# Slot loads ahead of the waits, no idle products, and two PSUM banks in turn, in a chain of graph layers

**Profiler page.** One profiled execution on the slowest core, in us unless ns is written; L12 is line 12 of the kernel. 1 busy time (PEld: TensorE's weight loads), 2 busy tenths in 40 slices (PEclk: granted clock), 3 DMA queues, 4 the chain that ended last, 5 costly groups with the idle time before them and its releaser, 6 DMA issues. The chain is left out here.

```text
span 5908.4 us, 131057 instructions
## 1 busy us (share of the span) xinstructions
PE 5160.3 (87%) x39618; PEld 4678.8 (79%) x39619; DVE 3534.8 (60%) x6596; ACT 2912.5 (49%) x7204; POOL 3630.3 (61%) x3226
## 2 busy tenths in 40 slices
PE   3999999879997777776999799988999599999998
PEld 2888888779997777776999789977888477777776
DVE  4555555467775555554333588875778355666655
ACT  0555555512222555554444488885777244444443
POOL 3444444167775544443777677857666477777773
PEclk9999999989998887888999899999999799999999
DMA  1444444445555554554555444444445222222222
GB/s 32 164 162 162 165 163 162 166 150 204 196 202 171 169 170 164 175 176 142 172 174 175 122 145 141 149 118 135 153 153 153 58 70 71 70 73 70 70 75 56
DMA packets 287989, 812.17 MB, mean 137 GB/s; under 512 B 89636, under 2 KB 90820, under 8 KB 265446
## 3 DMA queue, kind: packets, MB, share of 16 engines
q1 hardware_dynamic: 184998, 691.40, 32.4%
q0 software_dynamic: 102848, 119.09, 9.8%
HBM read 467.70 MB, written 340.81 MB: 137 GB/s over the span
## 5 line engine op out<-in xcount | busy, mean ns | idle before, releaser
L686 PE MATMUL ps_all<-arena 128*128 x22400 | 2803.8, 285 | 493.6 <-issue 413.6
L686 PEld LDWEIGHTS ps_all<-arena 128*128 128x128 f32 x22400 | 2733.6, 202 | 629.0 <-issue 623.0
L636 POOL DMA_INDIRECT arena<-n_t,ix_now x800 | 922.1, 1153 | 669.5 <-issue 287.6
L636 POOL DMA_INDIRECT arena<-y_t,ix_now x800 | 893.1, 1116 | 366.7 <-issue 246.5
L657 DVE TENSOR_TENSOR arena<-iota,window 128x2048 f32<-128x2048 f32 x402 | 914.5, 2287 | 180.9 <-ACT bytes L1511 174.7
L636 POOL DMA_INDIRECT arena<-x_rows,ix_now x400 | 470.1, 1175 | 537.8 <-PE ps_all L686 416.5
L978 ACT ACTIVATE arena<-bytes 128x2048 f32<-128x2048 uint8 x300 | 567.1, 1905 | 348.7 <-PE ps_all L686 185.1
L1888 POOL DMA_INDIRECT store_a<-x_t,ix_now x400 | 467.2, 1168 | 188.8 <-issue 120.0
L1888 POOL DMA_INDIRECT store_a<-x_t,ix_dst x400 | 461.4, 1154 | 136.2 <-issue 136.2
L636 POOL DMA_INDIRECT arena<-x_t,ix_now x400 | 401.7, 1004 | 228.9 <-issue 119.6
L1413 PEld LDWEIGHTS ps_all<-w,tp 128*128 128x128 f32 x4000 | 478.4, 192 | 74.0 <-issue 73.2
(11 more groups left out here) (188 smaller groups left out, 8100.1 us busy)
## 6 DMA issues: line engine op xcount, KB each, us to landing
bytes<-hot_d SPq DMA_DIRECT2D x150, 512.0 KB
x_t<-store_a SPq DMA_DIRECT2D x150, 512.0 KB
load_b<-x_t SPq DMA_DIRECT2D x150, 512.0 KB
s_t<-store_a SPq DMA_DIRECT2D x50, 1024.0 KB
n_t<-store_b SPq DMA_DIRECT2D x50, 1024.0 KB
load_a<-s_t SPq DMA_DIRECT2D x50, 1024.0 KB
y_t<-store_b SPq DMA_DIRECT2D x100, 512.0 KB
load_a<-x_cols SPq DMA_DIRECT2D x50, 512.0 KB
```

The lines of the kernel that those rows point to most:

```text
L636: pool.indirect_dma_start(out=slot_rows(at, W, pitch), out_offset=None, in_=table, in_offset=bass.IndirectOffsetOnAxis(ap=ix_now[:, at:at ...
L686: last = pe.matmul(out(j, 2) if wide else out(j, 1), hot_matrices(at, j // GT)[:, k, j % GT, :], both(rows) if wide else rows, start=(k == ...
```

**Starting point.**

| | before |
|---|---|
| median of 3 runs (lowest, highest) | 5896.24 us (5880.76, 5913.06) |
| profiled execution's own time; its span | 5910.19 us; 5908.4 us |
| mean granted clock of TensorE | 0.947 |
| busy share: TensorE, weight loads, VectorE, ScalarE, GpSimd | 87%, 79%, 60%, 49%, 61% |

**Reference program.**

```python
x = layernorm(x + sage(x))     # three SAGE layers, 64 -> 128 -> 128 -> 64
x = layernorm(x + gcn(x))      # two convolutions
x = layernorm(x + gin(x))
x = layernorm(x + mpnn(x))     # edge MLP, sums by col, update MLP

def _sage_layer(h, src, dst, deg, w_self, w_neigh, b):
    h_neigh = segment_sum(h[src], dst, num_segments=N) / deg[:, None]
    return relu(h @ w_self + h_neigh @ w_neigh + b)

def gcn_conv(x, W, b, src, dst, N):         # s, d: the edges and one loop for each node
    norm = dis[s] * dis[d]                  # dis = rsqrt(degree)
    return segment_sum(norm[:, None] * (x @ W)[s], d, num_segments=N) + b
```

**Change tried.** The loading of slot numbers is taken out of `sums` and put in `places_of`; each pass calls it at a point ahead of the waits of the group that uses the numbers. `stay_warm`, which in the second convolution multiplied the identity by itself 9 times ahead of and 9 times behind one group's sums in each block, into a bank that nothing reads, is gone. In `Sage2`, `Gcn1` and `Gcn2` group `q` now has two banks, `q` and `q + 6`, used by even and odd blocks, so that the wait is for the reading of the sums two blocks before. In `Sage2` the order of TensorE's work is changed as well: the sums are taken half a block further ahead and the transposes of the next block come ahead of its last group.

```diff
@@ -667,18 +667,22 @@
         return hot_d[bass.ds(m * P, P), :]
-    def sums(pe, m, tiles, out, W, at):
-        first, n = tiles[0], len(tiles)
+    def places_of(m, tiles):
+        return [nc.values_load_multi_w_load_instructions(
+            slots[0:1, k, bass.ds(m * NT + tiles[0], len(tiles))], engines=(mybir.EngineType.PE,), min_val=0, max_val=RING - 1,
+            skip_runtime_bounds_check_because="the table holds remainders by RING")[1] for k in range(2)]
+    def sums(pe, tiles, out, W, at, places):
+        first = tiles[0]
         def both(ap):
             return ap.rearrange("p (o w) -> p o w", o=1).to_broadcast([P, 2, W])
-        places = [nc.values_load_multi_w_load_instructions(
-            slots[0:1, k, bass.ds(m * NT + first, n)], engines=(mybir.EngineType.PE,), min_val=0, max_val=RING - 1,
-            skip_runtime_bounds_check_because="the table holds remainders by RING")[1] for k in range(2)]
         for j in tiles:
             for k in range(2):
                 rows = ring[:, bass.ds(places[k][j - first] * W, W)]
@@ -780,15 +784,6 @@
                 V.tensor_tensor(tiles3(group(to, q)), tiles3(tmp[0][q][:, :]),
                                 stat[:, q, 4, :].unsqueeze(2).to_broadcast([P, GT, D]), ALU.mult).then_inc(S(f"out{q}"), 1)
-    def stay_warm(pe, use, n):
-        pe.wait_ge(S("warm"), before(use))
-        for k in range(n):
-            last = pe.matmul(ps[7][:, 0:P], ident[:, :], ident[:, :], start=(k == 0), stop=(k == n - 1))
-        last.then_inc(S("warm"), 1)
     class Pass:
...
@@ -912,23 +907,36 @@
             if windows:
                 ve.wait_ge(S(f"agg{q}"), now(m))
-                return ps[q][:, 0:GT * D]
+                return self.bank(u, q)[:, 0:GT * D]
             ve.wait_ge(S(f"sums{u}"), landed(f"sums{u}", i))
             return group(general_sums(u, D), q)
         def rows_in(self, pe, i, u):
             pe.wait_ge(S(f"rows{u}"), landed(f"rows{u}", i, ET))
-        def collect(self, pe, m, i, u, q):
+        def places(self, m, q):
+            return places_of(m, range(q * GT, q * GT + GT)) if exists(m) else None
+        def bank(self, u, q):
+            return ps[q]
+        def bank_free(self, pe, m, q):
+            pe.wait_ge(S(f"mean{q}"), before(m))
+        def collect(self, pe, m, i, u, q, places):
             if not exists(m):
                 return
             if q == 0:
                 self.rows_in(pe, i, u)
             pe.wait_ge(S(f"hot{q}"), now(m))
-            pe.wait_ge(S(f"mean{q}"), before(m))
-            sums(pe, m, range(q * GT, q * GT + GT), lambda j, n: ps[q][:, (j % GT) * D:(j % GT + n) * D],
-                 D, self.hot_at(u)).then_inc(S(f"agg{q}"), 1)
+            self.bank_free(pe, m, q)
+            sums(pe, range(q * GT, q * GT + GT), lambda j, n: self.bank(u, q)[:, (j % GT) * D:(j % GT + n) * D],
+                 D, self.hot_at(u), places).then_inc(S(f"agg{q}"), 1)
         def hot_at(self, u):
...
@@ -1084,6 +1092,15 @@
         stores = ((x1_t, store_a, D, ("out0", "out1")), (y1_t, store_b, D, ("y0", "y1")))
         consumed = ("pre0", "pre1")
+        def bank(self, u, q):
+            return ps[q + 6 * u]
+        def bank_free(self, pe, m, q):
+            if not isinstance(m, int) or m >= 2:
+                pe.wait_ge(S(f"mean{q}"), before(m - 1))
         inputs_ahead = 1
         tensor_behind = 4
         from_kept = True
@@ -1170,28 +1187,49 @@
         def front(self, pe, m, i, u, windows):
             if windows:
                 for q in range(2):
-                    self.collect(pe, 1, 0, 1, q)
-                self.collect(pe, 2, 1, 0, 0)
-        def tensor(self, pe, m, i, u, windows):
+                    self.collect(pe, 1, 0, 1, q, self.places(1, q))
+                for q in range(2):
+                    self.collect(pe, 2, 1, 0, q, self.places(2, q))
+            self.turn(pe, 0, 0)
             if windows:
-                self.collect(pe, m + 2, i + 1, u, 1)
+                self.collect(pe, 3, 1, 1, 0, self.places(3, 0))
+        def turn(self, pe, m, u):
+            if not exists(m):
+                return
             for q in range(2):
                 pe.wait_ge(S(f"out{q}"), now(m))
                 pe.wait_ge(S(f"ev{q}"), before(m))
                 pair_transposes(pe, group(store_a[u], q), ps[2 + q]).then_inc(S(f"tr{q}"), 1)
+        def tensor(self, pe, m, i, u, windows):
             if windows:
-                self.collect(pe, m + 3, i + 1 + u, 1 - u, 0)
+                places = self.places(m + 3, 1)
             for q in range(2):
                 pe.wait_ge(S(f"ev{q}"), now(m))
                 pe.wait_ge(S(f"y{q}"), before(m))
                 pair_products(pe, tp[q], wg1, ps[4 + q]).then_inc(S(f"mm{q}"), 1)
+            if windows:
+                self.collect(pe, m + 3, i + 1 + u, 1 - u, 1, places)
+                places = self.places(m + 4, 0)
+            self.turn(pe, m + 1, 1 - u)
+            if windows:
+                self.collect(pe, m + 4, i + 2, u, 0, places)
     class Gcn1(Pass):
         loads = ((y1_t, load_b, D),)
         stores = ((y2_t, store_b, D, ("y0", "y1")),)
         consumed = ("mean0", "mean1")
+        def bank(self, u, q):
+            return ps[q + 6 * u]
+        def bank_free(self, pe, m, q):
+            if not isinstance(m, int) or m >= 2:
+                pe.wait_ge(S(f"mean{q}"), before(m - 1))
         def take_block(self, ve, m, i, u, windows):
             V = nc.vector
@@ -1230,30 +1268,41 @@
                 self.widen(act, m, m // 2, m % 2, windows)
             super().scalar_loop(act, windows)
-        def front(self, pe, m, i, u, windows):
+        def front(self, pe, m, i, u, windows, places=None):
             if not exists(m):
                 return
             if windows:
-                self.collect(pe, *later(m, i, u), 0)
+                self.collect(pe, *later(m, i, u), 0, places or self.places(m + 1, 0))
+                places = self.places(m + 1, 1)
             for q in range(2):
                 pe.wait_ge(S(f"pre{q}"), now(m))
                 pe.wait_ge(S(f"ev{q}"), before(m))
                 pair_transposes(pe, tmp[1][q], ps[2 + q]).then_inc(S(f"tr{q}"), 1)
             if windows:
-                self.collect(pe, *later(m, i, u), 1)
+                self.collect(pe, *later(m, i, u), 1, places)
         def tensor(self, pe, m, i, u, windows):
+            places = self.places(m + 2, 0) if windows else None
             for q in range(2):
                 pe.wait_ge(S(f"ev{q}"), now(m))
                 pe.wait_ge(S(f"y{q}"), before(m))
                 pair_products(pe, tp[q], wg2, ps[4 + q]).then_inc(S(f"mm{q}"), 1)
-            self.front(pe, *later(m, i, u), windows)
+            self.front(pe, *later(m, i, u), windows, places)
     class Gcn2(Pass):
         loads = ((y2_t, load_a, D), (x1_t, load_b, D))
         stores = ((x2_t, store_a, D, ("out0", "out1")),)
         consumed = ("mean0", "mean1", "sum0", "sum1")
+        def bank(self, u, q):
+            return ps[q + 6 * u]
+        def bank_free(self, pe, m, q):
+            if not isinstance(m, int) or m >= 2:
+                pe.wait_ge(S(f"mean{q}"), before(m - 1))
         def pre(self, u):
             return lambda q: (tmp[1], sq)[u][q][:, :]
@@ -1303,13 +1352,11 @@
         def front(self, pe, m, i, u, windows):
             if windows:
-                self.collect(pe, *later(m, i, u), 0)
+                self.collect(pe, *later(m, i, u), 0, self.places(m + 1, 0))
         def tensor(self, pe, m, i, u, windows):
             if windows:
-                stay_warm(pe, m * 2, 9)
-                self.collect(pe, *later(m, i, u), 1)
-                stay_warm(pe, m * 2 + 1, 9)
+                self.collect(pe, *later(m, i, u), 1, self.places(m + 1, 1))
             self.front(pe, *later(m, i, u), windows)
...
@@ -1383,18 +1430,21 @@
             self.widen_group(act, *ahead, 1, windows)
         def tensor(self, pe, m, i, u, windows):
+            if windows:
+                places = self.places(m + 1, 0)
             for q in range(2):
                 pe.wait_ge(S(f"mean{q}"), now(m))
                 pe.wait_ge(S(f"ev{q}"), before(m))
                 pair_transposes(pe, load_a[q], ps[2 + q]).then_inc(S(f"tr{q}"), 1)
             if windows:
-                self.collect(pe, *later(m, i, u), 0)
+                self.collect(pe, *later(m, i, u), 0, places)
+                places = self.places(m + 1, 1)
             for q in range(2):
                 pe.wait_ge(S(f"ev{q}"), now(m))
                 pe.wait_ge(S(f"relu{q}"), before(m))
                 pe.matmul(ps[4 + q], wi1[:, :], tp[q][:, :], start=True, stop=True).then_inc(S(f"hid{q}"), 1)
             if windows:
-                self.collect(pe, *later(m, i, u), 1)
+                self.collect(pe, *later(m, i, u), 1, places)
             for q in range(2):
                 pe.wait_ge(S(f"relu{q}"), now(m))
                 pe.wait_ge(S(f"sum{q}"), before(m))
```

(30 more changed lines are left out.)

**Outcome.** Change in run time: -3.8%.

| | before | after |
|---|---|---|
| median (lowest, highest) of 8 runs each | 5899.11 us (5880.76, 5913.99) | 5678.52 us (5668.74, 5688.86) |
| ratio to before, 95% interval | | 0.9624 [0.9607, 0.9640] |
| profiled execution: span; mean granted clock | 5908.4 us; 0.947 | 5674.2 us; 0.956 |

The change made the kernel 3.8% faster. The span can be divided at one fixed VectorE instruction of each pass that reads PSUM, by its first execution in the trace; these times carry a profile's view of one execution each.

What follows compares the result with a forecast made beforehand. The prediction took a chain in the third SAGE layer (sums, VectorE's read, slot loads, next sums) as the bound; 240 us there and some 10 us of loads elsewhere gave 5896 - 250, held back to 5665 us, range 5590 to 5790.

Steps and rivals of the forecast that it cites:

- The third layer is bound by a chain, not by an engine: Third SAGE layer: no engine reaches three quarters of the stage; sums, VectorE's bank read, slot loads and next sums bound it.
- A block of 12 us, 240 us less: Third SAGE layer: each of 50 blocks falls from 16.8 us to an estimated 12 us, saving 50 x 4.8 = 240 us.
- Read and loads were counted together: Third SAGE layer: taking VectorE's bank read and the slot loads off the chain was counted within one 240 us gain.
- Starts the sums half a block earlier: Third SAGE layer: the change was said to start sums half a block earlier, within the 240 us gain.
- The first convolution gains nothing: First convolution: blocks of some 10 us, TensorE 95% busy at full clock, so nothing to give.
- The 222.8 us of idle products in the second convolution are worth nothing: Second convolution: GpSimd's gathers take 12.8 us of its 12.7 us blocks, so removing idle products counts nothing.
- The way in which it would have ended slower: TensorE stays at low clock: second convolution +65 us, third layer keeps 16.8 us blocks, 5960 us in all; chance of slower 0.05.
- Slot loads elsewhere, some 10 us less: Slot loads outside the third layer: the change was counted to save some 10 us.
- a reserve of 19 us: Whole kernel: the sum 5896 - 250 was "held back a little" to 5665 us.

**Why the prediction was right, and where a step was wrong.**

The main cause is settled. In the third SAGE layer of the kernel before, VectorE's read of a PSUM bank and the slot loads after it stood one behind the other ahead of one group of sums in each block, with TensorE's matmuls at a standstill for 4.24 us, and that group then ran at the low clock, 6.18 us against 3.68 us for 32 matmuls. The change took this away: the pass fell from 860.9 to 604.2 us, 257 us, where the kernel as a whole gained 221 us by the medians. With one bank and late loads put back in that pass alone the kernel took 5932.59 us, ratio 1.0042 to the kernel before: the gain was gone, 242 of the 257 us of that pass with it. What bounds the pass now is, by the trace, GpSimd: its gathers, which had waited 137.9 us in 400 for TensorE's sums, wait for them no longer and run one behind the other, 11.1 us for the 8 of a block.

- **The third layer is bound by a chain, not by an engine: right.** No engine was busy for more than 74% of it, and the standstill ahead of one group of sums was put down to read, then loads. The trace of the kernel before shows each link: read over at about 2500.54 us, loads from 2500.9 to 2503.4, sums at 2503.57.
- **A block of 12 us, 240 us less: right in kind, a little too cautious.** The prediction had TensorE at 10.4 us a block and GpSimd at 10.8, and added a margin for many engines near their limits. Blocks in the middle of the pass take 11.1 us (36 in 400 us), which is GpSimd's time: 8 gathers of 1.05 us and 0.34 us between them. So one of the engines that it listed sets the pace, almost without a margin; this is read from the trace, and no run had fewer or faster gathers. The low clock had added 2.5 us to one group of sums in a block; the clock was 0.81 in this pass and 0.99 after. The Trainium skill's page "TensorE: Matmul & The Clock Gate" ("HAM oscillation — how this bites in real kernels") has the same pattern, a wait between bursts of matmuls that makes each burst begin at the lower clock. The trace agrees: 6.18 us after the standstill, 3.68 us for the group that follows other work.
- **Read and loads were counted together, and that hid how they combine.** They are not two costs that add up. With the loads put back behind the waits, but two banks, the pass took 603.0 us, as with the whole change; with one bank, but early loads, 631.2 us. Either alone is enough for 230 to 258 us, because each link left alone is short (1.13 us of waiting for the read) or, in most blocks, covered by matmuls already issued. A second reason stands beside it: GpSimd's pace hides what is left. With two banks and late loads TensorE still stood 33.1 us in a stretch of 450, and GpSimd's gathers went on as with the change (288 and 287 in 400 us). The page "Advanced Engine Details and Errata" of the Trainium skill ("Engine Queue Depths") gives TensorE a queue of 64 instructions. The trace agrees that loads run beneath queued work, though no run here shows the depth: in one block of the kernel with two banks and late loads, two loads of 0.59 and 0.78 us ran beneath sums and transposes already issued, and the next sums began with no standstill.
- **"Starts the sums half a block earlier": wrong.** The prediction said so, and the description of the change as well. In both kernels TensorE's stream in this layer is products of block m, sums of m+3 (second group), transposes of m+1, sums of m+4 (first group); the change only rotates where the loop body begins, so that a load and its use lie in one body. With one bank and late loads put back and the rotated loop kept, the pass took 846.4 us against 860.9, so the rotation accounts for at most some 15 of the 257 us, by one profile of each kernel; the whole was 0.4% slower than before, since the first layer and the last pass kept their losses.
- **The first convolution gains nothing: right** (555.8 to 557.3 us). TensorE was busy 95% of it, and GpSimd's gathers filled it too (359 us of gathers and 121 us between them in a stretch of 480).
- **The 222.8 us of idle products in the second convolution are worth nothing: right.** The pass went from 685.3 to 678.2 us, and in the profiles of four other kernels in which it was left as changed it took 684 to 692 us, so the 7 us are no gain that can be told from chance. Put back, they cost nothing: 680.8 us for the pass, and a ratio of 0.9625 against 0.9624. TensorE waits for the gathered rows there, 186 us in a stretch of 600 us, while GpSimd issues one gather after another: 475 us of gathers and 123 us between them.
- **The way in which it would have ended slower, a low clock in the second convolution and in the third layer, half came true.** Without idle products the clock in the second convolution did fall, from 0.97 to 0.84. It cost nothing, since TensorE had that time to spare. In the third layer the clock rose instead, since the long standstills went.
- **Slot loads elsewhere, some 10 us less: wrong, and in sign.** The first layer lost 18.2 us and the stretch from the third block to the end 19.4 us; the second layer gained 8.2 us, for a reason that was not tried. In the first layer and in the last pass TensorE was already busy 95% and more, and the loads ahead of the sums had been covered by longer runs of matmuls; their new place is ahead of short transposes, where 0.45 us a block of the first layer shows as a standstill. In the third layer too the early loads leave standstills, 36.6 us in a stretch of 540 ahead of products and transposes, which GpSimd's pace hides. With the old place of the loads in these two passes alone the kernel took 5650.00 us, ratio 0.9569 [0.9547, 0.9591]: the change as made leaves about half a per cent there.

The forecast of 5665 us was 13.5 us too low, and that it came so near is partly luck. Its terms were off by more, in both directions: the third layer gave 17 us more than counted, the second convolution 7 us more, the loads elsewhere came out some 39 us worse than the gain of 10 counted for them (+18 and +19 for two passes, -8 for a third), and a reserve of 19 us that no row stood for was held back. These misses add up to -17 - 7 + 39 - 19 = -4 us; the rest, some 17 us, is that the two profiled spans differ by 234 us where the medians differ by 221, that the median of before moved by 3 us with more runs, and 1.5 us of the first convolution.

**What to carry to other kernels.**

Two waits in series on an engine's issue path may be cured by removing either one, as here, so price them as a chain and not as a sum: what the second cure adds is what the first leaves uncovered (here 27 us of 257 for the second bank, nothing for the early loads). Then ask which engine sets the pace once the chain is broken: here GpSimd's gathers, at 11.1 us a block, and they hid what was left of the loads. A register load was free here where work already issued covered it, and cost 0.45 us a block where it was moved ahead of short work in a pass in which TensorE was busy 95%. Before counting removed work as a gain, look for what the engine would wait on next: 222.8 us of matmuls were free here beside a saturated queue of gathers.

**What was not expected of the hardware.**

- The same load of 8 slot numbers took very different times: 1.61 and 0.77 us in the standstill of the kernel before, 0.59 and 0.78 us beneath running matmuls with two banks and late loads, but 1.40 and 0.77 us beneath running sums in the changed kernel (from 2198.2 us). Why is not settled; it was not tried.
- Standstills of 1.1 us in each block left the clock at 1.00 (3.78 us for the group behind them, with one bank in the third layer), where those of 4.2 us in the kernel before were followed by a group at the low clock (6.18 us).
- Transfers in the third layer went from 169 to 255 GB/s on one core with no wait of TensorE for them but 14.3 us in the 540 us from 1930 to 2470 us.
